# Cosine part added to the dots by an identity product on TensorE, with new instruction orders and filler products

## The edit

- For groups 8 to 15 (the last two pairs), a float32 product of a 0.05-scaled identity with the stored gained value is accumulated on the dots in PSUM; ScalarE takes the exponential from PSUM, and VectorE's `arg` is not made for them.
- `fill` issues bfloat16 products of ones whose results are not used: 12 before TensorE's first product, 3 while it waits for the first ScalarE copy, 2 before each of the maxima 0 to 7 and 1 before each of the maxima 8 to 15. The 34 such products ahead of the experts were there before.
- The normalised row for the experts (`payload`) is made by ScalarE from a scale and a bias, and no longer by VectorE, which makes the bias.
- A memset of `va` goes from VectorE to GpSimd; the bias row is made before the first turn of the normalised x; gains, maxima and the context's turns are reordered.
- The written-out orders of TensorE, VectorE, ScalarE and GpSimd in the main part are new (those of the last two are not shown; on ScalarE the exponentials, copies and sums of the pairs are interleaved in another order, with `payload(0..3)` near the end).

```diff
         DOT_BANKS = 3
-        DVE_COSINES = (0, 1, 2, 3)
+        ADDED = 2 * HG
...
+            g.memset(onesb[:], 1.0).then_inc(s["c_ones"], 1)
...
+            g.memset(va[:, :, :, HD:2 * HD], 1.0).then_inc(s["c_va"], 1)
...
+            g.tensor_scalar(twentieth, ident[:], 0.05, 1.0, ALU.mult, ALU.mult).then_inc(s["c_cen"], 1)
...
             def exponential(k):
-                act.wait_ge(s["arg_sb"], k + 1)
-                a.activation(group(k), group(k), ACT.Exp).then_inc(s["exp_sb"], 1)
+                if k < ADDED:
+                    act.wait_ge(s["arg_sb"], k + 1)
+                    a.activation(group(k), group(k), ACT.Exp).then_inc(s["exp_sb"], 1)
+                else:
+                    act.wait_ge(s["dot_ps"], k + 1)
+                    a.activation(group(k), ps[k % DOT_BANKS][:], ACT.Exp).then_inc(s["exp_sb"], 1)
 
...
+            def payload(p):
+                act.wait_ge(s["nb_sb"], p + 1)
+                if p == 0:
+                    act.wait_ge(s["c_pay"], 1)
+                for b in of_pair(p):
+                    last = a.activation(pay[:, b, 0:D], xs[:, b, :], ACT.Identity, bias=r1[:, 7, b:b + 1], scale=rstd[:, 4, b:b + 1])
+                last.then_inc(s["pay_sb"], 1)
...
-            v.memset(va[:, :, :, HD:2 * HD], 1.0)
...
-            normalise(0)
             dve.wait_ge(s["brow_ps"], 1)
             dve.wait_ge(s["l_bias"], 48)
             v.tensor_tensor(bqkr[:].rearrange("p (a q) -> p a q", a=2), ps[6][0:1, 0:128].rearrange("p (a q) -> p a q", a=2),
                             bcr[:].unsqueeze(1).broadcast_to([1, 2, 64]), ALU.add).then_inc(s["brow_sb"], 1)
+            normalise(0)
...
                 gain(k)
             maximum(0)
             maximum(1)
+            for k in range(HG, 2 * HG):
+                gain(k)
+            maximum(2)
+            maximum(3)
             dve.wait_ge(s["fold_ps"], 4)
             dve.wait_ge(s["least_ps"], 1)
             dve.wait_ge(s["l_b2"], 32)
...
             v.tensor_scalar(small[:], least2[:, 2:3], COS_EPS, None, ALU.is_lt).then_inc(s["small_known"], 1)
+            for k in range(2 * HG, GROUPS):
+                gain(k)
             for k in range(HG, 2 * HG):
-                gain(k)
-            maximum(2)
-            maximum(3)
-            for k in range(2 * HG, 3 * HG):
-                gain(k)
-            maximum(4)
-            maximum(5)
-            for k in range(3 * HG, GROUPS):
-                gain(k)
-            maximum(6)
-            maximum(7)
+                maximum(k)
 
             def guarded(k):
...
-            def payload(p):
+            def shifts(p):
                 pb = batches(p)
                 dve.wait_ge(s["rstd4"], p + 1)
                 dve.wait_ge(s["oh_sb"], p + 1)
+                v.scalar_tensor_tensor(r1[:, 7, pb], mv[:, 4, pb, 0], -1.0, rstd[:, 4, pb], ALU.mult, ALU.mult).then_inc(s["nb_sb"], 1)
                 v.scalar_tensor_tensor(r1[:, 5, pb], r1[:, 0, pb], -1.0, rstd[:, 4, pb], ALU.mult, ALU.mult).then_inc(s["rx_sb"], 1)
-                if p == 0:
-                    dve.wait_ge(s["c_pay"], 1)
-                for b in of_pair(p):
-                    last = v.tensor_scalar(pay[:, b, 0:D], xs[:, b, :], mv[:, 4, b, 0:1], rstd[:, 4, b:b + 1], ALU.subtract, ALU.mult)
-                last.then_inc(s["pay_sb"], 1)
 
             def counted(p):
                 dve.wait_ge(s["oh_sb"], p + 1)
...
-            arg(0); arg(1); arg(2); arg(3); arg(4); arg(5); maximum(8); arg(6); arg(7); divide(0); maximum(9); maximum(10)
-            qm_of(0); maximum(11); cosine_of(0); divide(1); arg(8); arg(9); arg(10); arg(11); maximum(12); qm_of(1); maximum(13)
-            cosine_of(1); maximum(14); gained_out(0); divide(2); maximum(15); x2_of(0); gained_out(1); stats_3(0); x2_of(1)
-            stats_3(1); arg(12); arg(13); qm_of(2); masked_maxima(0); arg(14); cosine_of(2); arg(15); masked_maxima(1)
-            recip_sums(0); x3_of(0); recip_sums(1); stats_4(0); gained_out(2); divide(3); x2_of(2); route(0); stats_3(2)
-            payload(0); counted(0); x3_of(1); gate_weight(0); qm_of(3); slots_of(0); cosine_of(3); masked_maxima(2); stats_4(1)
-            route(1); gained_out(3); recip_sums(2); counted(1); x2_of(3); stats_3(3); x3_of(2); payload(1); masked_maxima(3)
-            route(2); recip_sums(3); slots_of(1); x3_of(3); slots_of(2); counted(2); route(3); slots_of(3); stats_4(2); payload(2)
-            gate_weight(1); gate_weight(2); stats_4(3); payload(3); gate_weight(3)
+            maximum(8); arg(0); arg(1); maximum(9); arg(2); arg(3); maximum(10); arg(4); arg(5); maximum(11); divide(0); arg(6)
+            arg(7); maximum(12); qm_of(0); maximum(13); cosine_of(0); divide(1); gained_out(0); maximum(14); x2_of(0); maximum(15)
+            qm_of(1); stats_3(0); cosine_of(1); masked_maxima(0); divide(2); recip_sums(0); x3_of(0); gained_out(1); stats_4(0)
+            x2_of(1); qm_of(2); stats_3(1); cosine_of(2); route(0); divide(3); masked_maxima(1); counted(0); gained_out(2)
+            shifts(0); x2_of(2); recip_sums(1); stats_3(2); slots_of(0); qm_of(3); x3_of(1); masked_maxima(2); cosine_of(3)
+            recip_sums(2); route(1); x3_of(2); gained_out(3); stats_4(1); x2_of(3); stats_3(3); shifts(1); gate_weight(0)
+            stats_4(2); slots_of(1); masked_maxima(3); route(2); shifts(2); counted(1); recip_sums(3); gate_weight(1); x3_of(3)
+            gate_weight(2); stats_4(3); slots_of(2); route(3); shifts(3); counted(2); slots_of(3); gate_weight(3)
...
 
+            def fill(bank, n):
+
+                for _ in range(n):
+                    t.matmul(quads(bank), onesb[:], onesb[:].unsqueeze(1).broadcast_to([128, HALF, 128]), start=True, stop=True)
+
+            pe.wait_ge(s["c_ones"], 1)
+            fill(7, 12)
             pe.wait_ge(s["wc_diag"], 1)
...
             t.transpose(ps[4][:, 0:128], wq, ident[:])
             t.transpose(ps[4][:, 128:256], wk, ident[:]).then_inc(s["wT_ps"], 1)
+            fill(7, 3)
             pe.wait_ge(s["wT_sb"], 1)
             for j in range(2):
                 last = t.matmul(ps[5][:, 64 * j:64 * j + 64], wqT[:, j, :], wc[:], start=True, stop=True)
             last.then_inc(s["wc_ps"], 1)
-            pe.wait_ge(s["xn_done"], HALF)
-            turn4(2, xn, 0, "tT_ps")
-            pe.wait_ge(s["c_ones"], 1)
+            pe.wait_ge(s["c_ones"], 2)
             pe.wait_ge(s["brow_sb"], 1)
             bias_row = bqkr[:].unsqueeze(1).broadcast_to([1, HALF, 128])
             t.matmul(quads(4), ones1[:], bias_row, start=True, stop=False, skip_group_check=True)
+            pe.wait_ge(s["xn_done"], HALF)
+            turn4(2, xn, 0, "tT_ps")
             pe.wait_ge(s["wqk_sb"], 1)
             t.matmul(quads(5), ones1[:], bias_row, start=True, stop=False, skip_group_check=True)
             pe.wait_ge(s["xn_done"], B)
...
                     pe.wait_ge(s["max_sb"], k)
+                fill(max_bank(k), 2 if k < 2 * HG else 1)
                 for bb in range(PAIR):
...
             maxima(4)
             maxima(5)
             centre_ctx(0)
+            turn_ctx(1)
             cosines(3)
-            turn_ctx(1)
+            centre_ctx(1)
             maxima(6)
-            centre_ctx(1)
             maxima(7)
 
...
             def dots(k0):
 
                 pr = k0 // HG
+                pe.wait_ge(s["qsel"], 2 * (pr // 2 + 1))
                 for k in (k0, k0 + 1):
                     if k >= DOT_BANKS:
-                        pe.wait_ge(s["arg_sb"], k - DOT_BANKS + 1)
+                        pe.wait_ge(s["exp_sb" if k - DOT_BANKS >= ADDED else "arg_sb"], k - DOT_BANKS + 1)
                     else:
                         pe.wait_ge(s["cos_g"], GROUPS - 3 + k)
                 pe.wait_ge(s["mT_sb"], pr + 1)
-                pe.wait_ge(s["qsel"], 2 * (pr // 2 + 1))
                 for k in (k0, k0 + 1):
                     j = k % HG
...
                     for k in (k0, k0 + 1):
                         j, b = k % HG, PAIR * pr + bb
                         last = t.matmul(half_bank(k % DOT_BANKS, bb), kT[strip(j), b, :], qTm[strip(j), :, b, :],
-                                        start=False, stop=(bb == 1), skip_group_check=True)
-                        if bb:
+                                        start=False, stop=(bb == 1 and k < ADDED), skip_group_check=True)
+                        if bb and k < ADDED:
                             last.then_inc(s["dot_ps"], 1)
+                if k0 >= ADDED:
+                    pe.wait_ge(s["c_cen"], 2)
+                    pe.wait_ge(s["cos_g"], GROUPS)
+                    for k in (k0, k0 + 1):
+                        t.matmul(ps[k % DOT_BANKS][:], twentieth, group(k), start=False, stop=True,
+                                 skip_group_check=True).then_inc(s["dot_ps"], 1)
 
             def mix(p, i):
...
-            dots(0); turn_maxima(1); maxima(8); dots(2); mix(0, 0); dots(4); mix(0, 1); dots(6); turn_back(0); project_input(0)
```

(64 more changed lines are left out.)

## What the kernel has to compute

```python
qq = einsum('bnsd,ndq->bnsq', Q, Wc2q) + bc2q      # 8 features a head; kq likewise from K
fid = einsum('bnsq,bntq->bnst', qq, kq) / max(qn * kn, 1e-8)
qw = fid * (1.0 + 0.1 * sin(fid * pi))
cw = einsum('bnsd,bntd->bnst', Q, K) / sqrt(HD)
aw = 0.5 * qw + 0.5 * cw
heads = softmax(aw) @ V
x1 = layernorm(x + heads @ Wo + bo)
qm = (x1 @ W1 + b1) @ Wm + bm
out = layernorm(x1 + (tanh(qm) * cos(qm * pi / 4) @ Wqo + bqo) @ W2 + b2)
# then: single-head attention over ctx with a mask, and a top-1 router over 16 experts
# of capacity 80, each gelu(t @ w1[e]) @ w2[e], scattered back to the tokens
```

## Where the time went without the edit

| | before |
|---|---|
| time, median of 3 runs | 194.97 us (192.9 to 196.81) |
| the profiled execution | 194.41 us, span 192.7 us |
| TensorE busy, share | 149.3 us, 77% |
| VectorE | 92.2 us, 48% |
| ScalarE | 71.1 us, 37% |
| GpSimd | 62.4 us, 32% |
| chain that ended last | TensorE 58%, VectorE 15%, ScalarE 9%, issue 7%, GpSimd 6%, DMA 3% |

### Profiler output for the unedited kernel

How to read it: one execution, slowest core, us unless ns; L and a number is a source line. 1 busy time by engine, 2 the same in 40 slices (tenths; PEclk the granted TensorE clock), 3 DMA queues, 4 the chain that set the end, 5 groups by cost and what they waited for, 6 DMA issues and landing times.

```text
span 192.7 us, 2847 instructions
## 1 busy us (share of the span) xinstructions
PE 149.3 (77%) x964; PEld 109.5 (57%) x964; DVE 92.2 (48%) x338; ACT 71.1 (37%) x198; POOL 62.4 (32%) x119
## 2 busy tenths in 40 slices
PE   0699998979944999798797883864991399999960
PEld 0448776846413658465484672642340289999960
DVE  7902953384660535648939998856510000122120
ACT  2114784074480534235417845260131121222210
POOL 4570099062000000303342261540275000555561
PEclk9999999555695556969969999555597555999998
DMA  6539999998000000000000100020012850000000
GB/s 126 96 103 325 325 344 343 321 320 250 0 3 5 0 3 0 0 3 0 0 0 0 32 0 29 0 86 29 0 55 76 181 94 0 11 26 12 19 19 13
DMA packets 18790, 15.66 MB, mean 81 GB/s; under 512 B 5647, under 2 KB 14008, under 8 KB 18774
## 3 DMA queue, kind: packets, MB, share of 16 engines
q1 hardware_dynamic: 17444, 14.10, 26.0%
q0 software_dynamic: 896, 1.35, 2.2%
q10 hardware_dynamic: 434, 0.01, 0.1%
HBM read 12.26 MB, written 3.56 MB: 82 GB/s over the span
## 4 chain that ended last, share of the span: by engine, by line
PE 58%; DVE 15%; ACT 9%; issue 7%; POOL 6%; DMA 3%; SPq 0%; POOLq 0%
PE bank L1365 8%; PE bank L1351 8%; PE bank L1070 6%; PE bank L1204 5%; DMA G<-slot_tokens 2%; POOL slot_tokens L455 2%; DVE md L772 2%; PE bank L1021 2%; PE bank L1124 2%; PE bank L1236 2%; PE bank L1252 2%; PE bank L1199 2%; PE bank L1217 1%; ACT md L632 1%; PE bank L1253 1%
## 5 line engine op out<-in xcount | busy, mean ns | idle before, releaser
L1365 PE MATMUL bank<-w2s,G 128*80 128x128 f32 x128 | 24.8, 288 | 0.0
L1351 PE MATMUL bank<-G,w1s 128*128 128x80 f32 x128 | 24.3, 290 | 0.0
L980 DVE SCALAR_TENSOR_TENSOR md<-bank,G 80x128 f32<-80x128 f32 x16 | 5.6, 347 | 37.1 <-PE bank L1365 37.1
L469 POOL DMA_INDIRECT out<-md,G x16 | 14.6, 911 | 26.7 <-DVE md L980 20.4
L1351 PEld LDWEIGHTS bank<-G,w1s 128*128 128x128 f32 x128 | 22.1, 224 | 0.0
L835 DVE SCALAR_TENSOR_TENSOR G<-G,bank 128x512 f32<-128x512 f32 x16 | 10.3, 683 | 15.6 <-PE bank L1204 15.6
L1365 PEld LDWEIGHTS bank<-w2s,G 128*80 128x80 f32 x128 | 15.3, 162 | 0.0
L765 DVE SCALAR_TENSOR_TENSOR G<-G,bank 128x512 f32<-128x512 f32 x16 | 10.3, 680 | 10.4 <-ACT G L550 10.4
L385 POOL TENSOR_SCALAR ve<-md 128x2 f32<-128x2 f32 x4 | 0.8, 191 | 43.9 <-ACT md L598 43.8
L675 ACT ACTIVATE G<-bank 128x320 f32<-128x320 f32 x16 | 7.0, 437 | 21.3 <-PE bank L1351 21.3
L1070 PE MATMUL bank<-md,kh 32*128 32x256 f32 x64 | 13.1, 526 | 1.9 <-DVE G L765 1.6
(11 more groups left out here) (244 smaller groups left out, 316.0 us busy)
## 6 DMA issues: line engine op xcount, KB each, us to landing
w1s<-in_L_ffn_w SPq DMA_DIRECT2D x4, 1024.0 KB, 12.2
slot_tokens<-blank SPq DMA_DIRECT2D x1, 1290.0 KB, 12.7
G<-slot_tokens SPq DMA_DIRECT2D x4, 162.5 KB, 3.8
G<-slot_tokens SPq DMA_DIRECT2D x2, 320.0 KB, 6.0
xs<-in_x SPq DMA_DIRECT2D x2, 256.0 KB, 3.6
G<-in_L_attn_W SPq DMA_DIRECT2D x2, 256.0 KB
cx<-in_ctx SPq DMA_DIRECT2D x1, 512.0 KB, 4.2
mk<-in_mask_BxSxS_fk SPq DMA_DIRECT2D x1, 512.0 KB, 5.5
```

The costliest lines, as they stand in the source:

```text
L469: g.indirect_dma_start(rows, bass.IndirectOffsetOnAxis(ap=xd[:, e, D + 1:D + 2].bitcast(U32), axis=0), eo[:, e, :], None, bounds_check=TOK ...
L1351: last = t.matmul(ps[5 + e % 3][:, c * CAP:(c + 1) * CAP], w1s[:, e, c * 128:(c + 1) * 128], xdT[:, e * CAP:(e + 1) * CAP], start=True, st ...
L1365: last = t.matmul(ps[EO_BANK[e % 3]][0:CAP, 0:128], hT[:, e % 3, c, :], w2s[:, e, c, :], start=(c == 0), stop=(c == 3))
```

## On the chip

Change in run time: -11.8%.

| | before | after |
|---|---|---|
| time, median | 195.53 us (192.9 to 196.81, 4 runs) | 171.3 us (169.41 to 171.91, 4 runs) |
| ratio after to before | | 0.8816, interval [0.8669, 0.8963] |
| span of the profiled execution | 192.7 us | 169.7 us |
| TensorE busy | 149.3 us, 77% | 145.2 us, 86% |
| VectorE / ScalarE / GpSimd busy | 92.2 / 71.1 / 62.4 us | 85.2 / 74.2 / 63.9 us |

The kernel is 24.2 us faster. The forecast was 6.5 us, at most 12.5. Executions of one kernel fall into faster ones and slower ones at a lower granted clock; every ratio and its interval here compare the faster ones alone, and the medians are of all. First the lines that answer to the rows of before, from the chain of waits, the stretches and the groups of the kernel after (columns as before).

The account below looks back on a forecast made before the run. No single engine full: one long dependent chain through TensorE, VectorE and ScalarE, many links priced by TensorE's clock. 194.97 - 3.5 - 2 - 3 + 2 = 188.5 us, range 182.5 to 195.5 us.

Parts of the forecast that it names:

- the prologue's clock: Prologue, 7.8 to 17.8 us: fillers warm TensorE's half-speed clock, some 5 us shorter, partly taken back by normalisation and fillers; -3.5 us.
- the middle: 55 to 75 us, granted clock averaging 0.59: fillers and denser order win back a quarter of half-clock time, about -2 us.
- the identity products against VectorE's load: Pairs 2 and 3: eight TensorE products replace eight VectorE additions; freed queue -3 us, products +2 us, net -1.
- The expert stage, 50 us, is untouched.: Expert stage behind pairs 2 and 3: its 50 us were taken as untouched by the change.
- mostly inside waits: Fillers ahead of the maxima: one or two per maximum, little full-array work, said to fall mostly inside TensorE's waits.
- The 0.47 us of the forecast: Fillers ahead of the maxima: a product of that shape was said to average 0.47 us.
- VectorE's freed queue -3: Pairs 2 and 3: VectorE loses eight additions (5.5 us) and 2.4 us of payload; about half, -3 us, reaches the end.
- identity products +2: Pairs 2 and 3: eight 128x512 f32 products (7.1 us) on TensorE were to add 2 us.
- The price of 0.89 us a product: Pairs 2 and 3: each identity product priced at 0.89 us on TensorE, against 0.68 us per VectorE addition.
- The feared outcome: Identity products at half clock, 13.7 us in all, fillers delaying maxima, prologue gain absorbed: about 199 us; slower by over 2%, chance 0.09.

## Afterwards

### Why the prediction was wrong

**The measured outcome and its main cause.** 195.53 us became 171.3. The main cause is the order in the lists that VectorE, ScalarE and GpSimd work off at two places. Among the sines, TensorE's next cosine products needed VectorE's gains 4 to 7. These stood behind eight small steps that fold weights and biases, which themselves waited 3.74 us for TensorE, and ScalarE's sines 4 to 7 stood behind copies that waited 5.38 us for the same product. In the chain of the kernel before:

```profile
36.41 1.68 PE bank L1139 x8
38.09 0.44 PE bank L1141 x2
...
39.05 0.29 DVE w2f L782
...
40.93 0.61 DVE G L765
...
41.67 3.77 PE bank L1070 x15
```

The waits of the two engines, in their timelines (idle time in brackets), and the same cosine products in the chain after the change:

```profile
38.55 0.18 ACT L559 ACTIVATE rin<-bank 128x8 f32<-128x8 f32 x1 [5.38 <-PE bank L1141]
39.05 0.28 DVE L782 TENSOR_TENSOR w2f<-bank,fb 9x128 f32<-9x128 f32 x1 [3.74 <-PE bank L1141]
...
40.86 2.46 DVE L765 SCALAR_TENSOR_TENSOR G<-G,bank 128x512 f32<-128x512 f32 x4
```
```profile
34.30 1.07 PE bank L1053 x15
```

TensorE's clock was at half from about 35 to 51 us. The cosine products took 3.77 us before and 1.07 after, more than the clock alone makes; before, they were issued while VectorE was still making the four gains that they wait for, one by one. With the new order of this place alone, the old kernel went from 195.45 to 185.26 us (lowest runs 192.14 and 181.81), with the stretch down from 39.1 to 28.3. At the end of the routing, a scatter waited for a reciprocal placed late in VectorE's list and held back the rstd of the last pair; an order of VectorE's list that mends this alone brought the old kernel from 196.2 to 185.73 us (ratio 0.957, some 8 us), with last rank product to last scatter down from 11.8 to 4.4. The Trainium skill, "TensorE: Matmul & The Clock Gate", in the section on the array's architecture, says that ScalarE and VectorE are strict first-in-first-out while TensorE may pull weight loads forward; the first agrees with both places here: VectorE's folding steps stood 3.74 us and its payload 1.12 us in a wait, and nothing behind them ran.

**The step that failed: the orders were left out of the sum.** The prediction's sum had terms for the prologue's clock (-3.5), for the middle (-2, "fillers and the denser order" by their effect on the clock) and for the identity products against VectorE's load (-1), and none for a wait that a new list takes away. The two places where lists held others up measured 8.8 and 8.4 us. The rows to see it were in the old trace: 4.3 us of VectorE's waits for the rstd of the last two pairs, a 3.74 us idle stretch of VectorE among the sines, and 11.8 us between the last rank product and the last scatter with only 3.64 us of VectorE's work in it.

**"The expert stage, 50 us, is untouched."** Wrong. Its code is untouched, its speed isn't. From the experts' first product to the end it took 36.9 us before and 32.8 after. The 34 fillers before it began right after the last rank product and ended at 145.2 us, over 6 us before the gathered rows came, and the granted clock was 0.50 from 152 to 164 us; now they end at 135.1 and the first transpose of the rows starts at once, because the stretch between shrank. With 78 fillers in the old kernel its experts took 32.8 us too, though its time moved by 0.7% only (192.59 us against 196.2, ratio 0.9933, interval to 0.9999).

**"The prologue, -3.5 us."** Right in mechanism and, for the prologue, in size: the first cosine product came 3.4 us sooner (26.5 to 23.1), and with all new fillers taken out of the changed kernel it came at 26.9 us again, so the moved memset and bias row gave nothing there. The same prologue reached it at 21.8 us in two further kernels, one without the fillers ahead of the maxima and one without the identity products, so the gain runs from 3.8 to 5.1 us by when the clock rose. The effect did not end there: with only the prologue's fillers the kernel took 165.14 us and with no new filler 171.8. The Trainium skill, "TensorE: Matmul & The Clock Gate", in the section on the clock gate, says that the clock is at half by default and that how many products run at half before it rises varies from run to run. The first agrees with the 1.71 us product after an idle start, and the second with one stretch of the same 16 records that took 3.36 us in one kernel's trace and 1.84 in the two others.

**"Fillers win back part of the half clock in the middle, -2 us."** Wrong in sign for the fillers. The 24 ahead of the maxima cost time: with only them removed the changed kernel took 165.14 us instead of 171.3. The sines' stretch was shortened by the order: from 39.1 us to 30.3 with all fillers, 29.9 with none and 27.0 with the prologue's alone. They were called "mostly inside waits"; the chain of the kernel after shows them as links of their own. The 0.47 us of the forecast is the length of one record, and the records overlap: 34 of them took 10.1 us, 0.30 each.

**"VectorE's freed queue -3, identity products +2."** The net of -1 was too small: with VectorE making all sixteen additions again, the changed kernel took 174.25 us, 2.95 more, and the part from the first product with V to the last rank product 4.1 us more. The sum counted no change of the clock: over that part it was 0.79 with the products and 0.70 without, and TensorE's busy time hardly differed (58.4 and 57.6 us). Why the clock was higher with them was not tried. The price of 0.89 us a product was a misreading, the mean of one record where a product is two; the row behind it gives 3.2 us for two products, partly at half clock, and the eight cost 7.9 us, near the 7.1 of the sum by luck. The feared outcome, products at half clock and 199 us, did not come.

**What stays open.** The parts are not independent, and the two orders were not put into the old kernel together. Which single line of the sines' new order matters most was not tried, VectorE's or ScalarE's; nor was the split of that gain between fewer waits and the higher clock. The payload's move to ScalarE and the rest of the main part's order have no run of their own; that part was 2.0 us longer after the change.

### What to carry to other kernels

When a change rewrites the order of an engine's list, read the old list against the trace: for every wait ahead of which an engine stands, ask which ready instruction behind it someone else needs, and price that, since here the two stretches with such waits gave 17 of 23 us. Filler products paid here where TensorE would wait anyway and heavy work follows: 15 in the prologue were worth 6.7 us, and 78 instead of 34 ahead of the experts took their stretch from 36.9 to 32.8 us. They must reach until that work is ready. In a chain they cost their own length: 24 of them cost 6.2 us. Compare two traces by events and not by equal windows: a stage whose code is untouched can change by 4 us through the clock it inherits.

### What the runs showed of the hardware

- The granted clock of a trace's first stretch can't be trusted here: it reads 1.00 from 8 to 16 us in the kernel before while a 512-column float32 product took 1.71 us, twice the 0.86 us of such a product at 17.8 us.
- Fillers don't ensure a warm clock: with 12 and 3 of them in the prologue the profiled execution of the kernel after ran 16 later records in 3.36 us (granted clock 0.50 from 12 to 14 us, with TensorE busy without a gap from 8 us), and those of two kernels with the same prologue in 1.84 us.
- TensorE can be busy without a gap and stay at half clock for long: from 56 to 64 us of the kernel after, while it made dots and products with V, its stretch reads

```profile
56.00:64.00 8.00, 8.00 (x50) 5.52 (x48) 3.65 (x8) 2.02 (x4) 0.00 (x0) 0.50 0.00 0
```

and the clock was back at 1.00 from 66 us. It had fallen at about 48.5 us, in a gap of 1.21 us without a product. In the kernel before it fell at about 58.5 us, in a gap of 4 us, and stayed at 0.50 until 75 us. Why it stayed low there was not tried.
- The clock can fall without a long gap: in the kernel before with the tail's new order it was 1.00 while fillers ran up to 151.4 us, then came four gaps of 0.28 to 0.57 us ahead of and between the experts' first transposes, the last at 154.7 us, and from 156 us the clock was 0.50. In the kernel before with 78 fillers, which reached the rows, it was 1.00 from 152 to 164 us. That the gaps did it was not tried apart.
